# Attention with bit-linear feed-forward on 8 cores: another order for the feed-forward's vector work, for the attention's blocks and their weight loads, and for the first loads

## The chip, the cores and the metric

The kernel runs as one program on the 8 cores of one Trainium2 chip. The metric is device time in microseconds (us), taken on the slowest core; lower is better. The cores exchange no data: each of them computes two of the sixteen sequences. An engine name is used as in the profile: PE is TensorE (matmuls), PEld its weight loads, DVE is VectorE, ACT is ScalarE, POOL is GpSimd, SP is SyncE, which here only issues transfers.

## The reference, cut to what matters

The input is 16 sequences of 2048 tokens, 1024 wide. A layer of attention (16 heads of 64) on the normalised input is normalised again and added to it; then a feed-forward of two bit-linear layers (ternary weights, activations rounded to 8 bits by token) with a depthwise convolution over three tokens between them is treated in the same way.

```python
q = einsum('bsd,hde->bhse', x, wq) + bq          # x: the normalised input; k and v alike
scores = softmax(einsum('bhse,bhte->bhst', q, k) / sqrt(64))
att = einsum('bhst,bhte->bhse', scores, v) ...   # heads side by side
y = att @ wo.T + bo

def bit_linear(x, w):
    xq = round(x * 127 / max|x| of the token) / ...
    wq = clip(round(w / mean|w|), -1, 1) * ...
    return einsum('bsd,hd->bsh', xq, wq)
h = bit_linear(x, w1)                            # 1024 -> 4096
h = silu(depthwise_conv1d(h, conv_w, conv_b))    # over 3 tokens
y = bit_linear(h, w2)                            # 4096 -> 1024
# both: x + layernorm(y)
```

## The kernel before

Each core goes through its two sequences s one after the other, and each sequence through four stages. Every engine has a program of its own, written out by hand in the order in which it is to run; semaphores (`wait_ge`, `then_inc`) tie the engines together, and an engine that waits holds up all that stands behind it. Ahead of all stands `_p0` (L118 to 137), a block by itself: SP loads six small constants, POOL sets three and loads the biases `bv` and `bo`, and all engines meet behind it.

**Front** (part of `_attention`). For 16 tiles of 128 tokens: SP loads x (`load_x`, L245), DVE takes statistics (`stats`, L576), ACT normalises (L748), PE transposes, DVE copies (`x_copy`, L655), PE makes the values (`values`, L432), DVE moves them out (`v_evac`, L647). Four buffers hold x. POOL loads the weights of the values (L281, semaphore `wv_in`), then parts of wq and wk (L289). `load_x(4)` waits for `wv_in`.

**Attention**. 8 pairs of heads by 4 blocks of 512 queries give 32 blocks; a block has 16 steps of 128 keys, so 512 steps t, with k = t mod 16. At each step PE makes the scores of both heads of step t+2 (`scores`, L448), ACT takes the exponentials of step t (L760, 128x1024) into one of four buffers, and PE multiplies exponentials and values into the sums of the block (`attv_round`, L467, in psa). One extra column of ones in the value weights makes the sum of the exponentials ride along, and it makes one head's weights 65 columns wide and the other's 128. Behind the last step of a block DVE copies the two halves of psa to SBUF (`take`, L665, semaphore `taken`), and only then may PE begin the next block's sums. SP moves the two rows of sums to DRAM (`move_sums`, L252, the park) and spreads them over 64 partitions each (L258); DVE inverts them (`invert`, L590) and multiplies (`scale`, L597). Between its own steps PE also projects q and k of the next pair (`project_round`, L387; the table ROUNDS gives each k a round and a count), DVE moves these out (`qk_evac`, L613 to 621), and PE sums the squares of q and k (`squares_round`, L404), whose largest DVE takes (`largest`, L627) to bound the exponent.

In the attention of sequence 0 the quantisation of the feed-forward's weights runs as well: POOL loads 32 tiles of 1 MB twice (`load_w`, L320, two buffers in `s_wst`). On the first pass DVE adds up their magnitudes (`magnitude`, L671, two in a block); on the second it makes them ternary (`to_ternary`, L690 and L695), and POOL casts them to 8-bit floats (L326, two buffers `wf8`) and stores them (L332). Both passes of DVE stand at k = 7 and k = 13.

**Projection**. The output projection, its normalisation, the sum with x, the rounding of the activations. The change doesn't touch it, but for a semaphore count.

**Feed-forward** (`_p5_ffn`). 32 steps P of `hidden(P)` (first layer, L1136) on PE, and 11 steps later `second(W)` with W = P - 11 (second layer, L1171). Four blocks b of 512 tokens have 8 steps P each. On DVE a step has `evacuate(P)` (L1222, which empties psa and psb), the convolution's sums (`add_right` L1251, `add_left` L1257, `left_products` L1245), `absolute` (L1269 or L1266) and `maximum` (L1275) for the largest of each token, and `quantise(P - 10)` (L1298, two instructions). Each 8 steps the largest of a block is folded (`fold_max`, L1279 and L1284), transposed by PE (`max_rows`, L1180), made into scales (`scale_chain`, L1201 to L1212), spread by PE (`spread`, L1153) and copied (`spread_copy`, L1290). POOL casts (`cast`, L1427). Of two token tiles at once ACT copies the result out of psc (`copy_f`, L1373), DVE takes statistics (L1309), POOL adds x (L1446), and the sum is stored. In the tail, P from 32, there is no `hidden` left, and PE has `second` alone.

## Time and profile before

| what | us |
|---|---|
| median of 3 runs | 2697.45 |
| fastest run | 2697.42 |
| profiled execution | 2698.32 |
| span of the profiled core (core 2, the slowest) | 2696.8 |
| first exponential of sequence 0 | 130.2 |
| attention 0 ends (last `take`) | 748.7 |
| feed-forward 0, from the first matmul to the last | 876.9 to 1387.5 |
| attention 1 | 1488.7 to 2044.6 |
| feed-forward 1, to the last matmul | 2171.7 to 2676.7 |

The span runs from the first to the last instruction of the core, and 1.5 us of the execution lie outside it. PE is busy for 86% of the span, DVE for 68%, ACT for 66% and POOL for 23%; the stages differ, so each has to be read by itself.

### The profile page before, as it was taken

To read this page: it belongs to the slowest core of one execution; us is meant where nothing else is said; L and a number is where in the kernel's file an instruction comes from. 1 tells how busy PE (TensorE), PEld (TensorE's weight loads), DVE (VectorE), ACT (ScalarE), POOL (GpSimd) and SP (SyncE) were. 2 spreads that over 40 slices of the span, in tenths; PEclk is the share of its full clock that TensorE was granted. 3 is DMA by queue.
4 is the path that set the end of the run, shared out by engine and by line. 5 is a ranking of instruction groups with operands and counts; after the bars stand their busy time and mean duration, and the time that the engine had idled before them with its cause. 6 is when DMAs were issued, how large, how long until landed. Compare 5 with 4: busy or idle time off the path is not lost. (4 is left out here: it accounts for less than half of the span.)

```text
span 2696.8 us, 46170 instructions; the slowest of 8 cores (2685.0 to 2696.8 us)
## 1 busy us (share of the span) xinstructions
PE 2327.1 (86%) x14630; PEld 1043.1 (39%) x14630; DVE 1824.1 (68%) x2605; ACT 1776.2 (66%) x1812; POOL 611.1 (23%) x553
## 2 busy tenths in 40 slices
PE   4998888888775979999789899999987787999986
PEld 2443333333233434444334344444432343444432
DVE  4667777777587777887757355555546867777773
ACT  1198888888846755556221899999995676555531
POOL 1100001333355002243541000000003600232345
PEclk9999999999888989999999999999999898999998
DMA  7643333454633311121355100000012431111112
GB/s 158 111 140 130 123 126 127 147 143 139 198 117 126 118 48 55 63 76 66 96 162 105 26 14 16 17 17 17 17 48 79 141 133 47 56 63 71 64 62 78
DMA packets 76611, 238.81 MB, mean 89 GB/s; under 512 B 8032, under 2 KB 16352, under 8 KB 76128
## 3 DMA queue, kind: packets, MB, share of 16 engines
q0 software_dynamic: 41696, 126.36, 16.4%
q1 hardware_dynamic: 34688, 109.51, 11.9%
q8 instruction: 132, 2.16, 0.3%
q14 instruction: 95, 0.78, 0.1%
HBM read 210.94 MB, written 42.21 MB: 94 GB/s over the span
## 5 line engine op out<-in xcount | busy, mean ns | idle before, releaser
L760 ACT ACTIVATE s_pt<-psc,s_bnd 128x1024 bf16<-128x1024 f32 x1024 | 1065.0, 1120 | 137.1 <-PE psa L467 83.9
L467 PE MATMUL psa<-s_pt,s_vsb 64*128 64x512 bf16 (+1 forms) x4056 | 669.3, 387 | 63.5 <-DVE s_ivfm L665 62.0
L1171 PE MATMUL psc<-s_w2q,s_gact 128*128 128x512 fp8e4 x2048 | 457.9, 383 | 23.1 <-POOL s_gact L1427 14.0
L448 PE MATMUL psc<-s_qk 64*128 64x512 bf16 x2048 | 414.5, 385 | 62.9 <-ACT s_pt L760 53.7
L1382 ACT ACTIVATE s_gact<-s_hb,cb_sb,cw_sb 128x512 bf16<-128x512 bf16 x256 | 187.5, 803 | 304.7 <-DVE s_hb L1234 304.7
L387 PE MATMUL psb<-s_xn,s_xqfm 64*128 64x512 bf16 x1744 | 348.9, 379 | 12.0 <-DVE s_bnd L627 11.7
L1427 POOL CAST s_gact<-s_yi 128x1024 bf16<-128x1024 int16 x128 | 181.1, 1442 | 677.6 <-DVE s_yi L1298 677.5
L467 PEld LDWEIGHTS psa<-s_pt,s_vsb 64*128 64x128 bf16 (+1 forms) x4056 | 198.6, 100 | 289.9 <-issue 241.4
L1171 PEld LDWEIGHTS psc<-s_w2q,s_gact 128*128 128x128 bf16 x2048 | 201.7, 99 | 271.2 <-issue 36.8
L1136 PE MATMUL psa<-s_xqfm,s_w1g 128*128 128x512 bf16 x1024 | 244.5, 391 | 19.7 <-DVE s_sgb L1290 10.7
L590 DVE RECIPROCAL s_ivfm<-s_ivfm 128x512 f32<-128x512 f32 x64 | 214.2, 3346 | 41.7 <-DMA s_ivfm<-sums 41.7
L448 PEld LDWEIGHTS psc<-s_qk 64*128 64x128 bf16 x2048 | 126.8, 94 | 284.2 <-issue 255.3
L1136 PE MATMUL psb<-s_xqfm,s_w1g 128*128 128x512 bf16 x1024 | 234.0, 379 | 0.0
L627 DVE TENSOR_REDUCE s_bnd<-psb 128x1 f32<-128x512 f32 x128 | 82.5, 685 | 180.1 <-PE psb L404 179.9
L1298 DVE TENSOR_TENSOR s_yi<-s_gact,s_sgb 128x1024 int16<-128x1024 bf16 x128 | 163.3, 1317 | 13.5 <-POOL s_gact L1427 12.2
L387 PEld LDWEIGHTS psb<-s_xn,s_xqfm 64*128 64x128 bf16 x1744 | 108.9, 93 | 144.3 <-issue 127.5
L665 DVE COPY s_ivfm<-psa 65x512 f32<-65x512 f32 (+1 forms) x128 | 82.0, 680 | 120.0 <-PE psa L467 92.0
L1390 ACT ACTIVATE s_s<-s_hb,cw_sb 128x512 bf16<-128x512 bf16 x256 | 162.8, 707 | 0.0
L1136 PEld LDWEIGHTS psa<-s_xqfm,s_w1g 128*128 128x128 fp8e4 x1024 | 100.0, 100 | 140.2 <-issue 34.7
L345 POOL TENSOR_TENSOR s_bnd<-s_bnd,phalf_sb 128x1 f32<-128x1 f32 x16 | 14.4, 901 | 590.0 <-DVE s_bnd L636 590.0
L1136 PEld LDWEIGHTS psb<-s_xqfm,s_w1g 128*128 128x128 fp8e4 x1024 | 97.7, 98 | 113.3
L1222 DVE TENSOR_TENSOR s_hb<-psb,s_ivfm 128x1024 bf16<-128x1024 f32 x64 | 78.3, 1223 | 87.4 <-PE psb L1136 71.6
(128 smaller groups left out, 2767.7 us busy)
## 6 DMA issues: line engine op xcount, KB each, us to landing
s_wst<-w_t POOLq DMA_DIRECT2D x64, 1024.0 KB, 6.0
s_w1g<-w1q SPq DMA_DIRECT2D x64, 512.0 KB, 3.2
s_wst<-x SPq DMA_DIRECT2D x32, 512.0 KB, 4.1
s_ivfm<-sums SPq DMA_DIRECT2D x128, 128.0 KB, 2.9
s_xb<-x SPq DMA_DIRECT2D x32, 512.0 KB, 3.9
x2scr<-s_xb SPq DMA_DIRECT2D x32, 512.0 KB, 2.6
s_x2b<-x2scr POOLq DMA_DIRECT2D x16, 1024.0 KB, 5.2
out<-s_x2b POOLq DMA_DIRECT2D x32, 512.0 KB, 3.8
```

The costliest lines, as they stand in the source:

```text
L387: ins = t_.matmul(bank(proj), wt[rows, c0:c0 + 128], xn1[rows, dc * S + nb * 512:dc * S + (nb + 1) * 512], start=(r == 0), stop=(r == 15))
L448: ins = t_.matmul(scp[t % 2][:, h * 512:(h + 1) * 512], kbuf(p)[r, kt * 128:kt * 128 + 128], qbuf(p)[r, qb * 512:qb * 512 + 512], start=Tr ...
L467: ins = t_.matmul(acc[0:out, h * 512:(h + 1) * 512], vsb[rows, v1:v2], exps(t)[rows, h * 512:(h + 1) * 512], start=(kt == 0 and r == 0), s ...
L590: v.reciprocal(ivr[:, 1024:1536], ivr[:, 1024:1536]).then_inc(nrm)
L627: v.reduce_max(small(n // 8, n % 2 * 4 + n % 8 // 2), bank(n), AX.X).then_inc(sq_max)
L760: a.activation(exps(t), scp[t % 2][:], AF.Exp, bias=small(p, 13)).then_inc(ex)
L1136: ins = t.matmul(hps[h][:, (c - 2 * h) * 512:(c - 2 * h + 1) * 512], w1g[:, w0:w0 + 128], xqfm[:, x0:x0 + 512], start=(dc == 0), stop=(dc ...
L1171: ins = t.matmul(fps[:, f0:f0 + 512], gact[:, g0:g0 + 128], w2q[:, c * D + nb * 512:c * D + (nb + 1) * 512], start=(c == 0), stop=(c == HC ...
L1298: v.tensor_tensor(rounded(u), gview(W, u), bass.AP(sgb, pr * 256, [[512, 128], [0, 4], [1, 256]]), ALU.mult).then_inc(quant)
L1382: a.activation(gchunk(P, c), hrow(P, c, 1), AF.Identity, bias=sb["cb"][:, cc:cc + 1], scale=sb["cw"][:, 3 * cc + 1:3 * cc + 2])
L1390: ins = a.activation(s2[:, o:o + 512], hrow(P, c, 2), AF.Identity, scale=sb["cw"][:, 3 * cc + 2:3 * cc + 3])
L1427: g.tensor_copy(gview(W, u), rounded(u)).then_inc(cst)
```

## The change

There are three groups of edits.

At the start the block of constants is gone. A class `Constants` spreads its loads over the front's own queues: SP issues the first identity matrix, x tiles 0 to 3, and the other constants only then; POOL loads the value weights in two halves by columns with the biases between them, and wq and wk behind them. `load_x(4)` waits for the first half (`wv_a`). PE makes the first half of the values of tiles 0 and 1 at i = 2 and 3, then waits for the second half (`wv_b`).

In the attention the order within a block is another. The rounds of projections begin at k = 9 in place of 8; squares and `largest` move from k = 6 to 7, `qk_evac` from 2 to 4, `invert` and `scale` from 10 to 9, and `magnitude` or `to_ternary` from 7 and 13 to 1 and 12. `take` is one copy of 128x1024, and the weights of both heads are 128 columns wide. There are five buffers of exponentials, and ACT waits for the sums of step t-4. POOL's two loads of a block stand together behind the spread of the last block's sums (semaphore `moved`). `wf8` has one buffer, and the cast (`to_f8`) stands apart from the store.

In the feed-forward `quantise` stands ahead of `evacuate`, and the tail has two in a step; the largest of a block is folded at the head of its step; `spread` 1 and 2 stand behind `second` in place of ahead of it; `max_rows(3)` stands between the two token tiles of `second(22)`; and `copy_f` goes by token tile.

```diff
-    ROUNDS = [(0, 1), (1, 2), (3, 1), (4, 2), (6, 1), (7, 2), (9, 2), (11, 1), (12, 2), (14, 2)] + [(0, 0)] * 6
+    ROUNDS = {9: (0, 2), 10: (2, 2), 11: (4, 1), 12: (5, 2), 13: (7, 1), 14: (8, 2), 15: (10, 1),
+              0: (11, 1), 1: (12, 2), 2: (14, 1), 3: (15, 1)}
...
         def load_x(i):
             if i == 4:
-                sp.wait_ge(wv_in, 16)
+                if s == 0:
+                    consts.load(sp)
+                sp.wait_ge(wv_a, 16)
...
-        g.dma_start(wv.rearrange("p (dc he) -> p dc he", dc=DC),
-                    dr["wv_t"][:].rearrange("(dc p) he -> p dc he", p=128)
-                    ).then_inc(wv_in, 16)
+        for nb, done in enumerate((wv_a, wv_b)):
+            if s == 0 and nb:
+                consts.load_biases(g)
+            g.dma_start(wv.rearrange("p (dc he) -> p dc he", dc=DC)[:, :, nb * 512:(nb + 1) * 512],
+                        dr["wv_t"][:, nb * 512:(nb + 1) * 512].rearrange("(dc p) he -> p dc he", p=128)
+                        ).then_inc(done, 16)
...
+        def to_f8(u):
+            g.wait_ge(w_int, 2 * u + 2)
+            if u >= 1:
+                g.wait_ge(w_st, 16 * u)
+            g.tensor_copy(wf8[:], wr8[:], saturate=False).then_inc(w_f8)
...
-        for j in range(64):
-            if s == 0 and 1 <= j < 63:
-                load_w(j + 1)
-            if j % 8 == 6 and j < 62:
-                bound_root(j // 8 + 1)
-            if s == 0 and j >= 32:
-                store_f8(j - 32)
+        for B in range(32):
+            if s == 0:
+                if B >= 17:
+                    to_f8(2 * B - 33)
+                if B >= 1:
+                    g.wait_ge(moved, 32 * B)
+                if B >= 17:
+                    store_f8(2 * B - 33)
+                load_w(2 * B + 1)
+                if B == 16:
+                    pass
+                elif B < 31:
+                    load_w(2 * B + 2)
+            if B % 4 == 3 and B < 31:
+                bound_root(B // 4 + 1)
+            if s == 0 and B >= 16:
+                to_f8(2 * B - 32)
+                store_f8(2 * B - 32)
...
-            if t >= 4:
-                a.wait_ge(av, t - 3)
+            if t >= 5:
+                a.wait_ge(av, t - 4)
...
+    def rounded_at(P):
+        if P < 35:
+            return [P - 10] if P >= 10 else []
+        return [W for W in (2 * P - 45, 2 * P - 44) if W < NW]
...
+                if P % 8 == 1 and 17 <= P < NP + 8:
+                    absolute(P - 2)
+                    maximum(P - 2)
+                    fold_max((P - 9) // 8)
+                if P % 8 != 2 or P == 34:
+                    for W in rounded_at(P):
+                        quantise(W)
                 if P < NP:
                     evacuate(P)
+                if P == 9:
+                    absolute(7)
+                    maximum(7)
+                    fold_max(0)
                 if 1 <= P <= NP:
                     add_right(P - 1)
+                if P == 9:
+                    scale_chain(0)
...
             def copy_f(q):
-                a.wait_ge(sl, 4 * q + 4)
                 if q >= 1:
                     a.wait_ge(fin, 2 * q)
-                a.activation(fsb[:], fps[:], AF.Copy).then_inc(cpd)
+                for j in range(2):
+                    a.wait_ge(sl, 8 * q + 7 + j)
+                    a.activation(fsb[:, j * D:(j + 1) * D], fps[:, j * D:(j + 1) * D],
+                                 AF.Copy).then_inc(cpd)
```

One block of attention 0 on DVE, in the first half of the stage, from one `take` to the instruction ahead of the next (`s_ivfm` holds the sums, `s_wst` a tile of weights). Before:

```order
L665 COPY s_ivfm<-psa 65x512 [waits s0p3_norm_step,s0p3_sums_spread,s0p3_attv_done]
L665 COPY s_ivfm<-psa 128x512 [waits s0p3_attv_done]
L613 TENSOR_SCALAR s_qk<-psb,bq_sb 128x512 [waits s0p3_qk_done]
L621 TENSOR_TENSOR s_sq<-s_qk 128x512 [waits s0p3_qk_out_step,s0p3_squares_summed]
L616 TENSOR_SCALAR s_qk<-psb,bk_sb 128x512 [waits s0p3_qk_done]
L621 TENSOR_TENSOR s_sq<-s_qk 128x512 [waits s0p3_qk_out_step,s0p3_squares_summed]
L627 TENSOR_REDUCE s_bnd<-psb 128x1 [waits s0p3_squares_summed] x2
L671 TENSOR_REDUCE s_wsum<-s_wst 128x1 [waits w_raw_in0]
L590 RECIPROCAL s_ivfm<-s_ivfm 128x512 [waits s0p3_sums_spread]
L597 TENSOR_TENSOR s_attn<-s_ivfm 64x512 [waits s0p3_norm_step]
L597 TENSOR_TENSOR s_attn<-s_ivfm 64x512
L671 TENSOR_REDUCE s_wsum<-s_wst 128x1 [waits w_raw_in1]
```

And now:

```order
L700 COPY s_ivfm<-psa 128x1024 [waits s0p3_norm_step,s0p3_sums_spread,s0p3_attv_done]
L705 TENSOR_REDUCE s_wsum<-s_wst 128x1 [waits w_raw_in0]
L650 TENSOR_SCALAR s_qk<-psb,bq_sb 128x512 [waits s0p3_qk_done]
L658 TENSOR_TENSOR s_sq<-s_qk 128x512 [waits s0p3_qk_out_step,s0p3_squares_summed]
L653 TENSOR_SCALAR s_qk<-psb,bk_sb 128x512 [waits s0p3_qk_done]
L658 TENSOR_TENSOR s_sq<-s_qk 128x512 [waits s0p3_qk_out_step,s0p3_squares_summed]
L664 TENSOR_REDUCE s_bnd<-psb 128x1 [waits s0p3_squares_summed] x2
L627 RECIPROCAL s_ivfm<-s_ivfm 128x512 [waits s0p3_sums_spread]
L634 TENSOR_TENSOR s_attn<-s_ivfm 64x512 [waits s0p3_norm_step]
L634 TENSOR_TENSOR s_attn<-s_ivfm 64x512
L705 TENSOR_REDUCE s_wsum<-s_wst 128x1 [waits w_raw_in1]
```

The first magnitude has moved from behind the largest (L627 before, L664 now) to right behind the copy, and the two copies have become one.

POOL in the second half of attention 0, two tiles of weights. Before:

```order
L326 CAST s_wf_87<-s_wr_86 128x2048 [waits w_int_step,w_stored0]
L332 DMA w1q<-s_wf_87 128x2048 [waits w_f8_done]
L320 DMA s_wst<-w_t 128x4x512 [waits w_int_step]
L326 CAST s_wf_87<-s_wr_86 128x2048 [waits w_int_step,w_stored1]
L332 DMA w1q<-s_wf_87 128x2048 [waits w_f8_done]
L320 DMA s_wst<-w_t 128x4x512 [waits w_int_step]
```

And now:

```order
L334 CAST s_wf_56<-s_wr_55 128x2048 [waits w_int_step,w_stored]
L342 DMA w1q<-s_wf_56 128x2048 [waits s0p3_sums_spread,w_f8_done]
L328 DMA s_wst<-w_t 128x4x512 [waits w_int_step] x2
L334 CAST s_wf_56<-s_wr_55 128x2048 [waits w_int_step,w_stored]
L342 DMA w1q<-s_wf_56 128x2048 [waits w_f8_done]
```

One store and both loads now wait for the spread of the sums, and every cast waits for the store ahead of it.

DVE in a feed-forward at P = 9, where the first block's largest values are folded (`s_hb` holds the first layer's result, `s_acc` the largest so far). Before:

```order
L1222 TENSOR_TENSOR s_hb<-psb,s_ivfm 128x2x512 [waits p5_h_done]
L1234 COPY s_hb<-s_hal 128x4x2 [waits p5_halo_evacuated]
L1251 TENSOR_TENSOR s_gact<-s_gact,s_s_11675 128x2048 [waits p5_products_done]
L1269 TENSOR_SCALAR s_atmp<-s_gact 128x2048 [waits p5_silu_done,p5_absmax]
L1257 TENSOR_TENSOR s_gact<-s_gact,s_s_11674 128x2048 [waits p5_summed,p5_left_product]
L1245 TENSOR_SCALAR s_s_11674<-s_hb,cw_sb 128x512 [waits p5_edges_set,p5_summed]
L1245 TENSOR_SCALAR s_s_11674<-s_hb,cw_sb 128x512 x3
L1275 TENSOR_TENSOR s_acc<-s_acc,s_atmp 128x2048 [waits p5_absmax]
L1279 TENSOR_TENSOR s_acc<-s_acc 128x1024 [waits p5_absmax]
L1284 TENSOR_TENSOR s_accf<-s_acc 128x512 [waits p5_folded]
L1201 TENSOR_REDUCE s_m_11683<-psb 128x4 [waits p5_max_transposed]
```

And now:

```order
L1276 TENSOR_TENSOR s_hb<-psb,s_ivfm 128x2x512 [waits p5_h_done]
L1288 COPY s_hb<-s_hal 128x4x2 [waits p5_halo_evacuated]
L1323 TENSOR_SCALAR s_atmp<-s_gact 128x2048 [waits p5_silu_done,p5_absmax]
L1329 TENSOR_TENSOR s_acc<-s_acc,s_atmp 128x2048 [waits p5_absmax]
L1333 TENSOR_TENSOR s_acc<-s_acc 128x1024 [waits p5_absmax]
L1338 TENSOR_TENSOR s_accf<-s_acc 128x512 [waits p5_folded]
L1305 TENSOR_TENSOR s_gact<-s_gact,s_s_11633 128x2048 [waits p5_products_done]
L1255 TENSOR_REDUCE s_m_11641<-psb 128x4 [waits p5_max_transposed]
```

The convolution's sums have moved from ahead of the fold (L1279 and L1284 before, L1333 and L1338 now) to behind it.

## Rows read from the trace of the kernel before

**Rows 1.** Windows by stage: span, busy us (instructions) by engine, granted clock, DMA share, GB/s.
```profile
130.20:748.70 618.50, 527.49 (x4053) 224.13 (x4050) 437.77 (x458) 532.04 (x512) 132.92 (x131) 0.96 0.45 141
1488.70:2044.60 555.90, 509.13 (x4041) 219.06 (x4042) 288.34 (x358) 532.92 (x512) 3.83 (x7) 1.00 0.06 20
```
**Rows 2.** Waits in attention 0: us in total, times, longest.
```profile
ACT s_pt L760 <- PE psa L467: 73.2, 48, 4.6
...
PE psa L467 <- DVE s_ivfm L665: 54.4, 31, 4.0
```
**Rows 3.** All copies of `take` in attention 0: instructions, min/median/max ns, first to last start.
```profile
L665 DVE COPY s_ivfm<-psa x64: 675/677/687, 149.4 to 749.3; 65x512 f32<-65x512 f32 x32, 128x512 f32<-128x512 f32 x32
```
**Rows 4.** Timeline, one block of the first half: start, us, engine; in brackets idle before, releaser.
```profile
299.41 1.27 DVE L665 COPY s_ivfm<-psa 65x512 f32<-65x512 f32 x2
...
300.76 0.51 SPq L252 DMA_DIRECT2D sums<-s_ivfm  x2
...
302.25 14.63 ACT L760 ACTIVATE s_pt<-psc,s_bnd 128x1024 bf16<-128x1024 f32 x14 [1.22 <-PE psa L467]
...
305.62 1.09 SPq L258 DMA_DIRECT2D s_ivfm<-sums  x2
...
307.20 1.29 DVE L627 TENSOR_REDUCE s_bnd<-psb 128x1 f32<-128x512 f32 x2 [3.03 <-PE psb L404]
...
308.40 2.27 DVE L671 TENSOR_REDUCE s_wsum<-s_wst 128x1 f32<-128x2048 f32 x1
...
310.60 3.34 DVE L590 RECIPROCAL s_ivfm<-s_ivfm 128x512 f32<-128x512 f32 x1
...
314.04 1.40 DVE L597 TENSOR_TENSOR s_attn<-s_ivfm 64x512 bf16<-64x512 f32 x2
```
**Rows 5.** Timeline, the first half of a ternary pass.
```profile
588.81 1.28 DVE L690 TENSOR_SCALAR s_wst<-s_wst,swcol_sb 128x2048 f32<-128x2048 f32 x1
```
**Rows 6.** Transfers, 450 to 690 us: count, KB each, median us to landing.
```profile
s_wst<-w_t POOLq DMA_DIRECT2D x24, 1024.0 KB, 7.7
...
s_ivfm<-sums SPq DMA_DIRECT2D x24, 128.0 KB, 5.2
```
**Rows 7.** Exponentials of attention 1, 1488.7 to 1965 us, columns as in rows 3.
```profile
L760 ACT ACTIVATE s_pt<-psc,s_bnd x437: 1104/1113/1140, 1488.7 to 1964.5; 128x1024 bf16<-128x1024 f32 x146
```
**Rows 8.** Timeline, the start.
```profile
10.23 47.59 SPq L245 DMA_DIRECT2D s_wst<-x  x12
...
34.74 6.12 PE L432 MATMUL psc<-s_attn,s_xn 128*128 128x512 bf16 x16 [6.83 <-DMA s_attn<-wv_t]
...
48.09 1.22 DVE L647 TENSOR_TENSOR s_vsb<-psc,bv_sb 128x1024 bf16<-128x1024 f32 x1
```
**Rows 9.** Transfers, 0 to 60 us.
```profile
s_xqfm<-wq_t POOLq DMA_DIRECT2D x1, 512.0 KB, 25.6
s_xqfm<-wk_t POOLq DMA_DIRECT2D x1, 512.0 KB, 33.4
```
**Rows 10.** Timeline of PE in feed-forward 1, P = 10, 11 and 18.
```profile
2259.22 1.09 PE L1180 MATMUL psb<-eye_sb,s_accf 128*128 128x128 f32 x4 [8.67 <-DVE s_accf L1284]
...
2274.34 5.90 PE L1136 MATMUL psa<-s_xqfm,s_w1g 128*128 128x512 bf16 x16 [5.37 <-DVE s_sgb L1290]
...
2384.95 2.05 PE L1153 MATMUL psa<-eye_sb,s_m 128*128 128x128 f32 x8 [2.27 <-DVE s_hb L1222]
```
**Rows 11.** Timeline of DVE in feed-forward 1, P = 9.
```profile
2252.04 1.22 DVE L1251 TENSOR_TENSOR s_gact<-s_gact,s_s 128x2048 bf16<-128x2048 bf16 x1
```
**Rows 12.** Timeline of PE in the tail of feed-forward 1.
```profile
2572.78 7.07 PE L1171 MATMUL psc<-s_w2q,s_gact 128*128 128x512 fp8e4 x32
2583.89 9.88 PE L1171 MATMUL psc<-s_w2q,s_gact 128*128 128x512 fp8e4 x32 [4.05 <-POOL s_gact L1427]
...
2607.05 2.05 PE L1153 MATMUL psa<-eye_sb,s_m 128*128 128x128 f32 x8 [4.12 <-DVE s_kc L1209]
```
**Rows 13.** Timeline, the last copy.
```profile
2677.13 1.88 ACT L1373 ACTIVATE s_fsb<-psc 128x2048 f32<-128x2048 f32 x1 [20.98 <-PE psc L1171]
```

252 lines of the change are left out of this document (135 added, 117 removed).

## The prediction

> **What bounds the kernel now.** I read the stages first, then inside each stage what ends the waits of the engine that sets its pace, and last the turns at which that engine stands still. Readers should see that no engine bounds the whole. In attention 0, ACT is busy for 532.0 of 618.5 us; in attention 1 it does the same 512 exponentials with 532.9 us busy, but in 555.9 us, and there POOL and the weight tiles are absent [rows 1]. So the difference of 63 us is what the quantisation of weights costs the attention beside it. ACT's own pace is 14.63 us for 14 steps, 1.045 us a step and 16.7 us for a block of 16 [rows 4]; before, a block takes (749.3 - 149.4 - 0.7) / 31 = 19.3 us in attention 0 [rows 3].
>
> Where does ACT stand? It waits for PE's sums in psa, 73.2 us, and PE in turn 54.4 us, in all 31 turns, for `take` [rows 2]: the next block's sums may not begin until DVE has copied the last ones. The timeline of one block shows why DVE is late. It waits 3.03 us for the squares before `largest`, and from there it works without a gap: largest 1.29, magnitude 2.27, reciprocal 3.34, products 1.40, and the second magnitude [rows 4]. That leads into the next `take`. In the second half of the stage the two ternary passes make it longer, and a turn costs ACT up to 4.6 us [rows 2].
>
> In the feed-forward PE sets the pace and is stopped at known places: 8.67 us before the transposes of the first block's largest values, 5.37 us before the next `hidden`, 2.27 us at `spread` 1 (and as much at 2) [rows 10], then in the tail 4.05 us for POOL's cast and 4.12 us for the scales [rows 12].
>
> **The change, part by part.** The sum starts from the profiled execution, 2698.3 us; the median of the three runs is 0.9 us below it.
>
> *Start.* Before, x and the value weights are requested at 10.23 us, since a block of constants stands ahead, and PE gets the weights at 34.74; the first values are out at 48.09 [rows 8]. Now both requests are among the first instructions, some 8 us earlier. Half of the weights (1 MB in place of 2) let x tile 4 go. Against that, the biases lie ahead of the second half, and `v_evac` needs all of the values. The bytes in the way are the same, so what is won is the 8 us of the earlier request, and `v_evac(0)` comes at about 40 us: -8, between -5 (the biases and constants take back some of it) and -12 (x tile 4 gains more).
>
> *Attention 0.* The first magnitude goes to k = 1, into time in which DVE waited, and `qk_evac`, squares and `largest` go later by one or two steps. What follows `largest` now is reciprocal and products at k = 9, and the second magnitude at k = 12. At ACT's pace k = 9 is 9.4 us after the turn, so 9.4 + 3.34 + 1.40 + 2.27 = 16.4 us [rows 4], just inside a block of 16.7 us. DVE's total work is no obstacle: 437.8 us over 32 blocks is 13.7 us each [rows 1]. One copy in place of two costs the same (1.27 us for the pair), and the fifth buffer lets ACT run one step further while `take` is under way. This needs the sums to be there at k = 9. Before, they were parked from 300.76 to 305.62, 4.86 us [rows 4], as a load was in flight; now POOL holds its loads back until the sums have been spread, and a load of the next tile then has until k = 12 (12.5 us) to land. I take 17.0 us for a block of the first half. In the second half a ternary pass is two instructions of 1.28 us [rows 5] in place of 2.27, and `wf8` has one buffer: each cast waits until the store before it has landed. The second store of a block stands behind two loads of 1 MB, of which one takes 7.7 us [rows 6], so I let it land some 3 us into the next block, where the ternary pass at k = 1 waits for the cast. `qk_evac` at k = 4 absorbs most of that. I take 17.6 us. To this I add, as estimates, 4 us for block 16 (two ternary passes in one place, one of them 2.6 us too many, and the mean) and 5 us for the last blocks, beside whose sums SP loads x (less than one load's 7.7 us). 16 x 17.0 + 16 x 17.6 + 9 = 563 us against 618.5: -56. The bounds: -84 if every block ran at ACT's 16.7 (32 x 16.7 = 534), and -20 if a block came to 18.7, since then only some of the turn's wait would be gone. I stand nearer to the first, because the block shown has the room, and only its order was wrong [rows 4].
>
> On this point the Trainium skill speaks against the change. At the start wq and wk, issued within 2 us of each other on POOL's queue, land 25.6 and 33.4 us after issue [rows 9]: the later one waits for the earlier. "DMA: Bandwidth & Descriptors", section "Queues, rings and completion order", says that each DMA engine keeps a ring for a queue row and drains it in turn with other rows, packet by packet; so a store behind two loads of its own row waits, while the sums on SP's row would share with loads. By that rule the store is late, as in the 17.6 above; if it passed the loads, a block of the second half would come to 17.2, and the sum would be 6 us lower. The same rule says that the sums need not wait for loads to end, which the 4.86 us for two rows of sums doesn't bear out [rows 4].
>
> *Attention 1.* No weights are quantised here; 437 exponentials from 1488.7 to 1964.5 make 17.46 us a block over 27 blocks [rows 7]. The fifth buffer, the projections behind the scores at k = 0 and one copy for two act here too. The floor is 16.7; I take 16.85: 27 x 0.61 = -16.5, from -20 (the floor) to -5 (if only the turn's wait is shortened).
>
> *Feed-forward, in each sequence.* At P = 9 the fold no longer stands behind three steps of the convolution's sums, of which the first takes 1.22 us [rows 11], so `max_rows` comes 3 x 1.22 = 3.7 us earlier, and at P = 10 the copy of the scales stands ahead of three more, of which one is half as long: 3 us earlier. After a standstill of 5.37 us the next 16 matmuls took 5.90 us [rows 10], and some of that goes with the standstill. Together -8, at most the whole 8.67 + 5.37. At P = 18 and 26 the fold is at the head of its step, and `spread` stands behind `second`, which covers the 2.27 us [rows 10] and a like wait before `max_rows`: -4.5 each. In the tail, from 2572.78 [rows 12] to the last matmul at 2676.7, PE has 12 `second` of 6.9 us (7.07 with the end of its last matmul), 82.9 us of work in 103.9. Two quantisations in a step, ahead of all else, remove the 4.05 us and the slow matmuls behind it (9.88 in place of 7.07); `max_rows(3)` between two tiles hides most of the 4.12 us; and the copy by tile halves the two waits that stand before the last groups of four. I take 12 of the 21 us. 8 + 9 + 12 = -29. The last copy of 1.88 us [rows 13] is done by half when the matmuls end, -0.9. Two sequences: -60. The bounds are -20, if quantisations ahead of `evacuate` only move the waits to `hidden` (which needs psa and psb emptied), and -91 if all named waits vanish.
>
> *At nothing.* Value weights of 128 columns for 65: a matmul still streams 512 columns, and only a quarter of PE's weight loads in an attention, some 1014 of 4050, get wider. They lie beside matmuls; were they bare and twice as long, it would be 1014 x 55 ns (224.13 us / 4050) = 56 us in each attention [rows 1]. `to_f8` apart from `store_f8` adds no instruction. `x` tiles and projections are as before.
>
> The sum: 2698.3 - 8 - 56 - 16.5 - 60 = 2557.8, on the median's footing **2557 us**.
>
> **The rivals.** (A) *The quantisation still sets the block of attention 0.* The loads now start later in a block (behind park and spread), so a pass may wait for its tile as long as `take` waited before, and that stage stays at 618.5. For it: a load takes 7.7 us here, a spread 5.2 [rows 6]. Against it: one load per pass, two buffers, and queues that are idle more than half of the time (0.45 DMA share) [rows 1]. 2557 + 56 = 2613. Chance 0.12.
>
> (B) *The feed-forward's waits only change places*, 10 us won in each of the two in place of 30: 2557 + 38 = 2595. Quantisation ahead of `evacuate` puts 2.3 us before PE's next bank; `second`, 6.9 us, covers it. 0.08.
>
> (C) *Slower: in the second half the weights become a chain.* Take, park, spread, two loads, pass: each now waits for the one before it. At the prices of a busy queue it is 1.27 + 4.86 + 5.2 + 7.7 + 7.7 + 2.6 = 29.3 us for a block [rows 4 to 6], for 16 blocks 16 x (29.3 - 19.3) = +160 on attention 0, while nothing is won in its first half: 2557 + 56 + 160 = 2773. It decides once a block of that half takes more than 19.3 + 84 / 16 = 24.6 us, which eats the 84 us of all other parts. Against it, the two loads overlap, and the first pass needs only its tile of the block before. 0.03.
>
> (D) *Every block at ACT's pace* (-84 and -20), the start at -12 and the feed-forward at -35 each: 2698.3 - 84 - 20 - 12 - 70 - 0.9 = 2511. 0.08.
>
> (E) *It doesn't do what it says*: the order of DVE isn't what holds `take`, but PE's own queue, and the turns stay; with the feed-forward at half, 2660 to 2700. The 3.03 us idle on DVE and the gapless stretch behind it [rows 4] speak against it. 0.03.
>
> **How the numbers follow.** My forecast has 0.66, with its own terms' scatter 2530 to 2585. The range takes in A, B and D whole: 2510 to 2618; C, E and tails, together under 0.2, are left out. What a measurement of this kernel can tell from no change is about 2%, 54 us: faster means under 2643.5. Forecast, A, B and D lie there, and some of the tails are on the other side: faster 0.92, within 2% 0.05, slower 0.03.
>
> **What the profile of the changed kernel would show.** Blocks of attention 0 of 17.0 and 17.6 us and of attention 1 of 16.9, with ACT's waits for psa nearly gone; park below 2 us and no load in flight beside it; the first values out at 40 us; no stop over 5 us at P = 10 and 11, none at P = 18 and 26, and 92 us from the last `hidden` to the last matmul. I am wrong if DVE waits for `w_raw` or POOL's cast at k = 1 or 12 for more than about 1 us a block, or if the reciprocal waits for the sums at k = 9.

## The result and the profile after

The changed kernel takes 2630.8 us (median; 2629.8 to 2633.9), against 2697.5 for the kernel before in the same comparison. The ratio is 0.9753, 95% interval 0.9734 to 0.9772, so it is 67 us faster. Medians here and below leave out the executions in which half or all of the chip ran longer at a lower granted clock (down to 0.80, mean of a core, in place of 0.96). The forecast was 2557, 141 us faster, with a range of 2510 to 2618: the direction was right, the size about twice too large, and the time lies outside the range. The profiled execution has core 6 as its slowest, with 2627.8 us; the eight cores lie between 2614.6 and 2627.8.

The stages of core 6, as windows, answer to [rows 1]; the columns are those. The third row is feed-forward 1 to the end.

```profile
123.30:720.70 597.40, 515.27 (x4053) 219.81 (x4052) 450.64 (x427) 530.01 (x512) 130.11 (x131) 0.96 0.45 145
1446.00:1987.60 541.60, 498.57 (x4045) 215.52 (x4046) 286.57 (x327) 526.25 (x513) 3.83 (x7) 1.00 0.06 21
2114.70:2627.80 513.10, 465.69 (x2352) 215.30 (x2352) 381.96 (x537) 264.76 (x321) 152.61 (x112) 0.96 0.20 72
```

Attention 0, from the first exponential on, is still 56 us longer than attention 1, nearly as much as before. To compare stages on all cores I took from both traces, for each core, the starts of the first and the last copy of `take` in each attention. "Middle" is from the last copy of attention 0 to the first of attention 1 (projection 0, feed-forward 0, front 1), "end" is from the last copy to the end of the span. Means of the eight cores, us:

| | first exponential | first copy | attention 0 | middle | attention 1 | end | span |
|---|---|---|---|---|---|---|---|
| before | 128.8 | 147.9 | 598.2 | 757.3 | 536.3 | 652.1 | 2691.8 |
| changed | 122.3 | 144.8 | 568.4 | 745.3 | 521.9 | 640.5 | 2620.8 |
| difference | -6.5 | -3.1 | -29.8 | -12.0 | -14.4 | -11.6 | -71.0 |
| forecast | -8 | -8 | -56 | -30 | -16.5 | -30 | -141 |

Half of the shortfall is in the two feed-forwards (36 us), the rest in attention 0 (26 us) and the start (5 us). Only attention 1 came out near its number, and the experiments show that this was by accident.

*Attention 0.* Waits from the first exponential to the last copy, core 6 (us in total, times, longest), answering to [rows 2]:

```profile
ACT s_pt L801 <- PE psc L477: 94.3, 71, 32.0
...
PE psa L500 <- DVE s_ivfm L700: 39.1, 31, 5.2
...
DVE s_wst L724 <- DMA s_wst<-w_t: 15.1, 11, 4.8
```

ACT's wait for the sums in psa (73.2 us before) is gone from the list. In its place stands a wait for the scores in psc: 94.3 us, of which 32.0 are those before the first exponential. The kernel before has that wait too (core 2):

```profile
ACT s_pt L760 <- PE psc L448: 39.6, 30, 31.0
```

Inside the stage ACT's two waits together thus fall only from 82 us (73.2 + 8.6) to 62. PE still waits for `take` in all 31 turns, 39.1 us for 54.4. The copies answer to [rows 3]; (720.7 - 147.5) / 31 is 18.5 us a block:

```profile
L700 DVE COPY s_ivfm<-psa x32: 1214/1218/1226, 147.5 to 720.7; 128x1024 f32<-128x1024 f32 x32
```

One block of the first half, for [rows 4]:

```profile
271.06 1.22 DVE L700 COPY s_ivfm<-psa 128x1024 f32<-128x1024 f32 x1
...
272.35 0.51 SPq L257 DMA_DIRECT2D sums<-s_ivfm  x2
...
273.89 1.09 SPq L263 DMA_DIRECT2D s_ivfm<-sums  x2
...
279.80 1.45 POOL L328 DMA_DIRECT2D s_wst<-w_t  x2 [16.30 <-DMA s_ivfm<-sums]
280.81 1.29 DVE L664 TENSOR_REDUCE s_bnd<-psb 128x1 f32<-128x512 f32 x2 [2.64 <-PE psb L431]
282.01 3.34 DVE L627 RECIPROCAL s_ivfm<-s_ivfm 128x512 f32<-128x512 f32 x1
...
285.46 1.40 DVE L634 TENSOR_TENSOR s_attn<-s_ivfm 64x512 bf16<-64x512 f32 x2
286.89 2.29 DVE L705 TENSOR_REDUCE s_wsum<-s_wst 128x1 f32<-128x2048 f32 x1
289.76 1.23 DVE L700 COPY s_ivfm<-psa 128x1024 f32<-128x1024 f32 x1 [0.59 <-PE psa L500]
```

The mechanism of the forecast is there: the sums are parked in 1.54 us (272.35 to 273.89) in place of 4.86, the reciprocal follows `largest` at once, and the second magnitude ends ahead of the copy. But DVE still waits 2.64 us for the squares, which now stand on PE a step later, at k = 7. The magnitude ahead of `qk_evac` isn't what makes them late: in attention 1, where there is none, `qk_evac` and `largest` start as long behind the copy as here (medians of all cores 3.39 and 8.0 us in both). This block takes 18.7 us. The fifteen blocks of the first half average 17.6 on this core (17.4 on the best), forecast 17.0, which is what a block of attention 1 takes with the same order.

At the turn into the second half three things come together (DVE and PE, core 6):

```profile
434.30 1.23 DVE L729 TENSOR_SCALAR s_wr<-s_wst 128x2048 int8<-128x2048 f32 x1 [1.85 <-POOL s_wf L334]
...
436.81 0.61 PE L500 MATMUL psa<-s_pt,s_vsb 64*128 64x512 bf16 x2 [5.16 <-DVE s_ivfm L700]
...
441.47 1.29 DVE L724 TENSOR_SCALAR s_wst<-s_wst,swcol_sb 128x2048 f32<-128x2048 f32 x1 [4.81 <-DMA s_wst<-w_t]
```

Two ternary passes with a cast between them put the copy 5.16 us late; PE, which had no matmul from 432 us on, then runs its pairs in 0.61 to 0.66 us in place of 0.39 to 0.41; and the next pass waits 4.81 us for its tile. The slow pairs go with the granted clock (columns of [rows 1]), which was 1.00 at 431 us, is 0.50 (1.2 GHz) from 434 to 440 us and 1.00 again at 441:

```profile
438.00:439.00 1.00, 1.00 (x8) 0.45 (x6) 0.00 (x0) 0.63 (x1) 1.00 (x1) 0.50 0.74 262
```

Blocks 16 and 17 take 23.5 and 22.3 us, where the forecast had 4 us more than 17.6 for one of them. The fourteen blocks behind them average 18.8 (18.4 on the best core), forecast 17.6.

*Start.* Timeline, for [rows 8]: first request of x, first values with the second half of their weights, first values out.

```profile
1.50 1.99 SPq L250 DMA_DIRECT2D s_wst<-x  x4
...
36.70 5.30 PE L460 MATMUL psc<-s_attn,s_xn 128*128 128x512 bf16 x16 [2.03 <-DMA s_attn<-wv_t]
...
39.54 1.23 DVE L684 TENSOR_TENSOR s_vsb<-psc,bv_sb 128x1024 bf16<-128x1024 f32 x1 [5.35 <-PE psc L460]
```

The values are out at 39.5, as forecast (40), and the first exponential comes 6.5 us earlier. But in block 0 on this core:

```profile
131.34 2.29 DVE L705 TENSOR_REDUCE s_wsum<-s_wst 128x1 f32<-128x2048 f32 x1 [11.80 <-DMA s_wst<-w_t]
```

The first magnitude, now at k = 1, stands in front of `qk_evac` and waits 11.80 us for the very first tile. Block 0, from exponential to copy, takes 24.2 us here in place of 19.1, and the first copy is where it was.

*Attention 1.* ACT's last 78 exponentials are one row:

```profile
1907.80 78.63 ACT L801 ACTIVATE s_pt<-psc,s_bnd 128x1024 bf16<-128x1024 f32 x78
```

That is 1.008 us a step. My floor of 1.045 us [rows 4] was no floor: the timeline joins exponentials between which ACT stands still for less than about 0.15 us, and the row of 14 holds several such stops. From start to start, the records of either kernel have 0.996 us in the steps without a stop (medians at k = 0, 9, 10 and 15 of attention 1), which is 15.9 us a block.

*Feed-forward 1.* PE's stops at P = 10, 11, 18 (twice) and in the tail, for [rows 10, 12]:

```profile
2198.92 1.09 PE L1232 MATMUL psb<-eye_sb,s_accf 128*128 128x128 f32 x4 [5.37 <-DVE s_accf L1338]
...
2211.07 4.44 PE L1186 MATMUL psa<-s_xqfm,s_w1g 128*128 128x512 bf16 x12 [2.40 <-DVE s_sgb L1344]
...
2315.20 3.61 PE L1186 MATMUL psb<-s_xqfm,s_w1g 128*128 128x512 bf16 x16 [1.70 <-DVE s_m L1255]
...
2327.63 3.61 PE L1186 MATMUL psa<-s_xqfm,s_w1g 128*128 128x512 bf16 x16 [1.01 <-DVE s_sgb L1344]
...
2521.76 5.30 PE L1221 MATMUL psc<-s_w2q,s_gact 128*128 128x512 fp8e4 x16 [3.00 <-POOL s_gact L1499]
...
2578.41 11.94 PE L1221 MATMUL psc<-s_w2q,s_gact 128*128 128x512 fp8e4 x42 [7.33 <-ACT s_fsb L1444]
```

The first two went from 8.67 and 5.37 to 5.37 and 2.40. At P = 18 other waits took the place of the old ones: PE now waits 1.70 us for the scales to be read out of psb and 1.01 for their copy, where it was 1.67 and 2.27. And the tail has a wait it didn't have, 7.33 us (9.03 in feed-forward 0). On core 2 the part with `hidden` became 13 and 10 us shorter (11 on the mean of the cores), the tail not at all: from the last `hidden` to the last `second` 105.2 and 103.8 us before, 105.2 and 104.0 now. What PE waited for is on POOL and ACT:

```profile
2567.66 2.89 POOL L1499 CAST s_gact<-s_yi 128x1024 bf16<-128x1024 int16 x2 [1.21 <-DVE s_yi L1352]
2570.51 6.58 POOL L1518 TENSOR_TENSOR s_x2b<-s_x2b,s_fsb 128x1024 f32<-128x1024 f32 x2
...
2577.24 1.94 ACT L1444 ACTIVATE s_fsb<-psc 128x1024 f32<-128x1024 f32 x2 [20.76 <-POOL s_x2b L1518]
```

ACT may not copy the next tiles out of psc until POOL has added x to the last ones, and that sum stood behind casts of tiles that PE wasn't to need for a while. The last copy of all, by tile, takes 1.02 us behind the last matmul, for 1.88 [rows 13].

### The profile page after: what moved, and what is told of

It reads as the page before. It is cut to its first block and busy times, and to the rows that moved or that the text cites. A ratio compares the mean times of both kernels' runs of the same rounds, so it can differ in the third digit from the quotient of the medians.

```text
span 2627.8 us, 46130 instructions; the slowest of 8 cores (2614.6 to 2627.8 us)
## 1 busy us (share of the span) xinstructions
PE 2302.0 (88%) x14634; PEld 1033.6 (39%) x14634; DVE 1848.4 (70%) x2541; ACT 1768.7 (67%) x1828; POOL 617.2 (23%) x555
## 5 line engine op out<-in xcount | busy, mean ns | idle before, releaser
L500 PE MATMUL psa<-s_pt,s_vsb 64*128 64x512 bf16 x4056 | 668.3, 382 | 60.3 <-DVE s_ivfm L700 50.7
L500 PEld LDWEIGHTS psa<-s_pt,s_vsb 64*128 64x128 bf16 x4056 | 188.0, 94 | 340.7 <-issue 310.3
L627 DVE RECIPROCAL s_ivfm<-s_ivfm 128x512 f32<-128x512 f32 x64 | 214.2, 3347 | 33.4 <-DMA s_ivfm<-sums 33.2
L664 DVE TENSOR_REDUCE s_bnd<-psb 128x1 f32<-128x512 f32 x128 | 82.6, 686 | 110.3 <-PE psb L431 109.8
L700 DVE COPY s_ivfm<-psa 128x1024 f32<-128x1024 f32 x64 | 78.2, 1222 | 100.2 <-PE psa L500 80.2
L1468 ACT ACTIVATE s_gact<-s_gact 128x2048 bf16<-128x2048 bf16 x64 | 121.3, 1895 | 25.2 <-DVE s_gact L1311 25.2
L355 POOL TENSOR_TENSOR s_bnd<-s_bnd,phalf_sb 128x1 f32<-128x1 f32 x16 | 8.8, 552 | 528.7 <-DVE s_bnd L673 528.6
```

The costliest lines, as they stand in the source:

```text
L500: ins = t_.matmul(acc[:, h * 512:(h + 1) * 512], v_weights(t, h, rows), exps(t)[rows, h * 512:(h + 1) * 512], start=(kt == 0 and r == 0), ...
L627: v.reciprocal(ivr[:, 1024:1536], ivr[:, 1024:1536]).then_inc(nrm)
L1468: a.activation(grp(P), grp(P), AF.Silu).then_inc(silu)
```

## The experiments

Theories at the outset: in the feed-forward's tail, POOL's order; in block 0, the first tile; in attention 0, the single `wf8` buffer with its late casts. Rivals: a tail bound by quantisation itself, and a DVE that is simply full. Medians are in us, ratios against the kernel before in the same comparison; intervals are about 0.002 to each side unless given. Stage lengths are means of eight cores as in the table above, each from one profiled execution. The edits are cut to the lines that matter. The traces of ffn_old, one_a_step and add_first, whose attention is as changed, have 569.9 to 571.0 us for attention 0 and 521.5 to 521.7 for attention 1, against 568.4 and 521.9 in the table; so 2 or 3 us in attention 0 show nothing.

**ffn_old.** The feed-forward of the kernel before in the changed kernel; the edit takes back the whole of the feed-forward's diff.

> The changed kernel with the feed-forward of the kernel before (the semaphore counts at its borders adapted); start and attention as changed. If the feed-forward's part is worth what the two traces show on one core (13.0 us between the last copy of attention 0 and the first of attention 1, 12.8 us behind attention 1), the time is 2630.8 + 26 = 2657. If it is worth the 60 us of the prediction and the loss lies wholly in attention 0, it is 2691.

Measured: 2653.8, ratio 0.9837; middle 756.4, end 652.8. The feed-forward's part is worth 23 us in all, 11 to 12 in each sequence, in place of 60.

**one_a_step.**

```diff
         def rounded_at(P):
-            if P < 35:
-                return [P - 10] if P >= 10 else []
-            return [W for W in (2 * P - 45, 2 * P - 44) if W < NW]
+            return [P - 10] if 10 <= P < 10 + NW else []
```

> The changed kernel with one quantisation and cast a step in the tail, as before, in place of two; all else as changed. Theory POOL: the two-a-step order only exchanges waits, its early casts being what delays the sum with x; the time stays within 6 us of 2630.8. Rival: the two-a-step order won what the tail won, and with one a step the tail is again as long as before: 2630.8 + 2 x 9 = 2649.

Measured: 2617.3, ratio 0.9701 (0.9680 to 0.9722). Both expectations missed: with one quantisation a step the kernel is 13 us faster, end 630.5 for 640.5. The sum with x now comes in time (POOL and ACT, core 6):

```profile
2556.01 6.59 POOL L1516 TENSOR_TENSOR s_x2b<-s_x2b,s_fsb 128x1024 f32<-128x1024 f32 x2
...
2565.42 1.02 ACT L1442 ACTIVATE s_fsb<-psc 128x1024 f32<-128x1024 f32 x1 [15.25 <-PE psc L1219]
```

ACT's copy is released by PE and no longer by POOL. So the two-a-step order of the tail, which the forecast valued at a gain, is a cost of 10 us in feed-forward 1; the rest of the feed-forward's edits are worth 21.6 there (652.1 to 630.5).

**add_first.** In the tail POOL makes the sum ahead of its casts; two quantisations a step stay.

```diff
             for P in range(NP + LAG + 3):
+                if P >= 37 and P % 4 == 1:
+                    residual((P - 17) // 4)
                 for W in rounded_at(P):
                     cast(W)
...
-                if P >= 17 and P % 4 == 1:
+                if 17 <= P < 37 and P % 4 == 1:
```

> The changed kernel, but in the tail of the feed-forward (P = 37 and 41) POOL makes the sum with x before the casts of that step in place of after them. Theory POOL: the last wait of the tail, 9.0 us in feed-forward 0 and 7.3 us in feed-forward 1, comes from the sum with x, which stands behind casts of tiles that PE needs only later, and holds the copy out of psc. Then both waits go nearly whole: 2630.8 - 14 = 2617 (2614 to 2620). Rival: the tail is bound by quantisation and casts themselves, and PE then waits as long for the casts that now stand behind the sum: 2628 to 2632.

Measured: 2622.1, ratio 0.9716, a little above the 2614 to 2620 of the theory; end 630.6, middle 743.7. The order on POOL alone brings feed-forward 1 to the same 630.6 as one_a_step. That settles the wait: sums behind casts, and not quantisation. In feed-forward 0 the tail became 10 us shorter as well (105.2 to 95.2, last `hidden` to last `second`, mean of the cores), but the middle only 1.6: from the last `second` to the first exponential of attention 1 it now takes 108.2 us in place of 99.6. POOL, which has the last sums of this feed-forward to finish before its part of the front, waits there 8.8 us for a store to land and 4.3 for the load behind it (core 6). That fits a front that waits for POOL and not for the last matmul; no run separates the two.

**mag0_late.**

```diff
-            if s == 0 and k == 1 and t < T // 2:
+            if s == 0 and k == (9 if t < 16 else 1) and t < T // 2:
                 magnitude(t // 16 * 2)
```

> The changed kernel, but the first magnitude of block 0 stands at k = 9 in place of k = 1; all other blocks as changed. Theory first tile: DVE stands 7.6 to 11.8 us in block 0 for the first weight tile, so that q and k of the next pair, their squares and the scores behind them come late; that eats on the slowest cores what the start won. Then the first copy comes 4 to 8 us earlier on them, and the time is 2624 (2622 to 2627). Rival: the block waits for something else, as the weights of the next projections: 2630 to 2632.

Measured: 2627.6, ratio 0.9738. Block 0 is back at 18.9 us on all cores and the first copy at 141.0 (144.8 as changed, 147.9 before), so the theory of the first tile stands. Attention 0 reads 571.8, which is 1 to 2 us above the three traces named at the head of this section. The time is 3 us below the changed kernel's, and the intervals overlap; so the gain is shown in block 0 and only likely at the end.

**pt4.** Four buffers of exponentials in place of five.

```diff
-        return pt[:, (t % 5) * 1024:(t % 5) * 1024 + 1024]
+        return pt[:, (t % 4) * 1024:(t % 4) * 1024 + 1024]
...
-            if t >= 5:
-                a.wait_ge(av, t - 4)
+            if t >= 4:
+                a.wait_ge(av, t - 3)
```

> The changed kernel with four buffers of exponentials in place of five, ACT waiting for the sums of step t-3; all else as changed. It is also the footing for the run with two wf8 buffers. If the fifth buffer is what shortened attention 1 by 14 us (its last five blocks went from 16.7 to 16.1 us, below the pace that I took for ACT's floor), these go back, and attention 0 loses somewhat too: 2645 to 2655. If the order of the blocks did it, the buffer costs nothing: 2630 to 2634.

Measured: 2675.6, ratio 0.9892 (0.9845 to 0.9939), far above both expectations: 45 us of the 67 go with one buffer. Attention 1 takes 549.7 us, 28 more than as changed and 13 more than before: without the buffer the new order makes attention 1 slower. Waits of ACT in attention 1 (core 6):

```profile
ACT s_pt L801 <- PE psa L500: 20.6, 30, 1.4
```

The wait for the sums is back in the turns; with five buffers the same view has none.

**buffer_only.** The kernel before, with the fifth buffer and, for the room, one `wf8` buffer; the edit is that of pt4 read backwards, and each cast now waits for the store ahead of it.

> The kernel before with one edit: five buffers of exponentials in place of four, ACT waiting for the sums of step t-4, and for the room one wf8 buffer in place of two. Theory buffer: what both attentions won comes from this buffer, 28 us in attention 1 and 16 us in attention 0 with the new order; with the old one it is worth about as much: 2698 - 44 = 2654 (2645 to 2665). Rival: the buffer is worth that only where the new order stretches the turn (with four buffers this order was 13 us slower in attention 1); with the old order it gives at most the floor of 16.7 us a block in attention 1 and little in attention 0: 2675 to 2692.

Measured: 2654.5, ratio 0.9827, the number of the first theory. Attention 0 takes 576.3 (598.2 before), attention 1 515.3 (536.3 before), with the old order:

```profile
L665 DVE COPY s_ivfm<-psa x64: 674/682/689, 1472.1 to 1987.4; 65x512 f32<-65x512 f32 x32, 128x512 f32<-128x512 f32 x32
```

As changed the same view of core 6 shows 522 us between these copies. So the buffer wins 22 and 21 us in the two attentions, the single `wf8` buffer included, and the new order then loses 7 in attention 1.

**wf8_two.** Two `wf8` buffers with four buffers of exponentials; to be read against pt4.

```diff
-            if u >= 1:
-                g.wait_ge(w_st, 16 * u)
-            g.tensor_copy(wf8[:], wr8[:], saturate=False).then_inc(w_f8)
+            if u >= 2:
+                g.wait_ge(w_st[u % 2], 16 * (u // 2))
+            g.tensor_copy(final(u), wr8[:], saturate=False).then_inc(w_f8)
```

> The changed kernel with two wf8 buffers, as before, for which one buffer of exponentials is given up (four); to be read against the run with four of these and one wf8. Theory single buffer: the casts wait for stores that stand behind two loads, slip into the next block, hold the ternary pass (7 to 9 us on DVE) and lie beside DVE's passes, which they slow (15 us in the second half). Then attention 0 is 15 to 24 us shorter than with four buffers alone. Rival, a full DVE: the second half of attention 0 is bound by DVE's own chain, and the buffer changes it by less than 5 us.

Measured: 2677.3, ratio 0.9912 (0.9866 to 0.9958); attention 0 586.4 against 584.8. My theory of the single buffer falls: in pt4 POOL's casts wait some 60 us for stores, here not at all, and nothing is won. (There was room for this with four buffers of exponentials only; the second half's blocks behind the turn take 18.7 us with four and 18.6 with five.)

**ungate.** Loads and stores no longer wait for the sums.

```diff
-                if B >= 1:
-                    g.wait_ge(moved, 32 * B)
```

> The changed kernel, but POOL's loads and stores of weight tiles don't wait for the spread of the sums; they go as soon as their buffers are free. If the wait costs (DVE stands 5 us in the first half and 10 us in the second for tiles that come late, and the stores with them), attention 0 is some 10 us shorter: 2621. If it pays, the sums are parked beside a load again (4.9 us in place of 1.5) and the reciprocal at k = 9 waits for them: attention 0 is 0.3 to 1 us a block longer, 2640 to 2660.

Measured: 2663.6, ratio 0.9839 (0.9773 to 0.9904); its runs scatter from 2649 to 2667, so the stage is the better measure: attention 0 595.5 for 568.4, 27 us longer, on core 6 nearly all in the first half (19.3 us a block). The block shows why:

```profile
203.68 0.51 SPq L257 DMA_DIRECT2D sums<-s_ivfm  x2
...
207.75 1.20 SPq L263 DMA_DIRECT2D s_ivfm<-sums  x2
...
215.13 3.35 DVE L625 RECIPROCAL s_ivfm<-s_ivfm 128x512 f32<-128x512 f32 x1 [3.40 <-DMA s_ivfm<-sums]
```

The park takes 4.07 us beside loads, and the reciprocal at k = 9 waits 3.40 us for the sums. The wait on `moved` pays, as the second theory said (the time lies a little above its range).

**tern_k5.** In the second half the first ternary pass stands behind `qk_evac`.

```diff
-            elif s == 0 and k == 1 and t > T // 2 + 16:
-                to_ternary(t // 16 * 2 - 32)
             if k == 4 and p + 1 < NPAIR:
...
+            if s == 0 and k == 5 and t > T // 2 + 16:
+                to_ternary(t // 16 * 2 - 32)
```

> The changed kernel, but in the second half of attention 0 the first ternary pass of a block stands behind the evacuation of q and k (k = 5) in place of ahead of it (k = 1). Theory order: the pass at k = 1, late by its wait for the cast, pushes q and k, PE's squares and the scores behind them back, 27 to 30 us of ACT's waits in the second half; then these shrink by half or more and the time is 2615 to 2620. Rival, a full DVE: the chain from one copy to the next is as long in either order, 2627 to 2633.

Measured: 2631.8, ratio 0.9733 (0.9688 to 0.9779); attention 0 567.3. No difference: the place of the pass isn't what holds the second half.

**thin_pass.** The first instruction of a ternary pass on 16 columns; the weights stay unscaled.

```diff
-            v.tensor_scalar(raw(k), raw(k), sb["swcol"][:, u // 16:u // 16 + 1], 1.0,
+            v.tensor_scalar(raw(k)[:, 0:16], raw(k)[:, 0:16], sb["swcol"][:, u // 16:u // 16 + 1], 1.0,
```

> The changed kernel, but the first of the two instructions of each ternary pass works on 16 columns in place of 2048, so the weights aren't scaled and the output differs; waits and signals are as before. Theory full DVE: in the second half of attention 0, DVE's chain from copy to copy sets the block (18.7 us on the slowest core), and some 49 us of it are taken away over 16 blocks; blocks come to 17.2 and the time to 2606 (2600 to 2615). Rival: the turn is set by the transfers (spread, loads, stores) that each pass waits for; then it stays within 5 us, 2626 to 2632.

Measured: 2619.1, ratio 0.9698, between the ranges of the two expectations; attention 0 556.3, 12 us shorter, for some 39 us of work taken from DVE. DVE's work is a part of the second half's limit, about 0.3 us for each one taken away, and not the whole.

**thin_cast.** POOL's cast on 64 columns; the quantised weights are wrong.

```diff
-            g.tensor_copy(wf8[:], wr8[:], saturate=False).then_inc(w_f8)
+            g.tensor_copy(wf8[:, 0:64], wr8[:, 0:64], saturate=False).then_inc(w_f8)
```

> The changed kernel, but POOL's cast of the ternary weights takes 64 columns in place of 2048 (the rest of the buffer is set to zero once, so the quantised weights are wrong and the output differs). Theory beside: casts that fall beside DVE's passes and products slow these by 15 us in all and hold them for another 8; then attention 0 is 12 to 23 us shorter, 2608 to 2619. Rival: DVE's own work is what counts and its slowed instructions lie in time that it would wait anyway: 2627 to 2633.

Measured: 2637.0, ratio 0.9767, above the ranges of both; attention 0 570.6. Casts beside DVE's passes do slow these (the first instructions of the 32 passes take 52 us together as changed, 41 here), but without them nothing is won. Of the two the rival stands.

**both_mended.** One quantisation a step, the sum first, and the first magnitude at k = 9: the three edits above.

> The changed kernel with three amendments together: one quantisation and cast a step in the tail, the sum with x ahead of the casts from P = 37, and the first magnitude of block 0 at k = 9. If their gains add up (11.3, part of 8.3, 2.3 us): 2614 to 2618. If sum-first gains nothing once there is one cast a step, and a later start of the loads gives back what block 0 wins: 2618 to 2621.

Measured: 2615.3, ratio 0.9686. The time lies in the range for gains that add up, but one a step and the sum first cure the same wait in feed-forward 1 and don't add up there (end 630.6, as with either alone).

**buffer_gate.** buffer_only, and in each block the first of POOL's two loads waits for the sums.

```diff
+            if s == 0 and j % 2 == 0 and j >= 2:
+                g.wait_ge(moved, 16 * j)
             if s == 0 and 1 <= j < 63:
                 load_w(j + 1)
```

> The kernel before with two edits: the fifth buffer of exponentials (as in the run with the buffer alone, 2654.8 us), and POOL's next load of a weight tile waiting in each block for the spread of the last block's sums. Theory gate: holding the loads back is worth 25 us in attention 0 whatever the order around it is (so much was lost, all in the first half, when the changed kernel ran without it); then the time is 2630 (2625 to 2638), and of the changed kernel's gain in the attentions nothing is due to its order. Rival: the gate pays only where the reciprocal comes early, at k = 9; with the old order, where it stands at k = 10, it changes little: 2648 to 2656.

Measured: 2655.6, ratio 0.9839; attention 0 577.3 for 576.3 without. The rival stands. The edit does hold the loads back: in the first half the sums are parked in 1.66 us (median) in place of 4.88. But with the old order the reciprocal hardly waits for them either way (0.04 us a block in buffer_only, mean of the first half; none here), while with the new one it waits 1.39 us in ungate and none as changed.

**old_order.** The changed kernel with the old order within a block, and one quantisation a step. The edit restores ROUNDS, the steps of squares, `qk_evac`, `largest`, `invert`, magnitudes and ternary passes, and with them POOL's old alternation of loads and stores; start, fifth buffer, one held-back load in each block, single copy and wide weights stay.

> The changed kernel with the order of the kernel before inside the attention's blocks (projections, squares, evacuations, largest, reciprocal, magnitudes and ternary passes at their old steps), but with its start, its fifth buffer, its loads behind the sums, its one copy and its weights 128 columns wide; and with one quantisation a step in the feed-forward's tail. Theory order: the new order is a cost; attention 1 takes 515 us as with the buffer alone (522 as changed), attention 0 some 551 (568 as changed), and the time is 2596 (2590 to 2605). Rival: the order pays in attention 0, and what attention 1 lost against the buffer alone comes from the wide weights or the one copy: 522 and 568 or more, and 2619 or more.

Measured: 2608.7, ratio 0.9665 (0.9647 to 0.9682). Attention 1 takes 513.7, so the wide weights and the single copy cost nothing and the order costs 8 us there. Attention 0 takes 576.7 for 568.4 (or 570 to 571 in the other traces with that order), so there it gains 6 to 8. The theory was right for attention 1 and wrong for attention 0.

**order_each.** both_mended, with the old order in attention 1 alone (each condition by s).

> The changed kernel with the three amendments together (one quantisation a step, the sum with x first, first magnitude at k = 9; 2615.7 us), and in attention 1 alone the old order within a block. Theory: the new order won 8 us in attention 0, where weight passes share DVE, and lost 8 in attention 1, where there are none; then attention 1 falls from 522 to 514 us and the time to 2608 (2605 to 2610). Rival: what the old order won in the run with it everywhere came from the start or the feed-forward, and attention 1 stays at 520 or more: 2613 to 2617.

Measured: 2609.0, ratio 0.9658 (0.9637 to 0.9679); attention 1 513.6, attention 0 570.7. The two effects are separate. Blocks show where they lie. In attention 0 the new order takes 17.6 us a block of the first half (old_order 17.9) and 18.6 for the last fourteen (19.1), but 46.4 for the two blocks of the turn (39.4), so the turn gives back more than half of its gain. In attention 1 the steps k = 12 and 13 take 1.50 and 1.19 us as changed and 1.08 and 1.01 with the old order, of which k = 1 and 2 give back a part; ACT waits there for scores (9.9 us in 27 stops of the changed kernel, core 6). No run moves these projections or the turn alone. With old_order, from which it can't be told, this is the fastest kernel of the study with the reference's outputs, 22 us below the changed one and 92 below the one before.

## Why the prediction was wrong

What is missing of the forecast (74 us on the median, 70 on the mean of the cores) lies in three terms: feed-forward (36), attention 0 (26), start (5). A fourth, the buffer, was put at nothing; without the 43 us that it won the miss would have been far larger.

*The step "at nothing".* The fifth buffer was mentioned as letting ACT run a step further, without a term, and the order of the blocks was given all of -56 and -16.5. Measured, the buffer is worth 22 and 21 us (buffer_only), two thirds of the whole gain. The profile had it in the open: ACT waited for psa in the turns, 73.2 us [rows 2], and I traced that wait to `take` and to DVE's order behind it, and didn't ask what another buffer does to a wait of four steps' depth. `av` counts steps whose sums are made, so with four buffers the exponentials of k = 4 wait for the sums of k = 0, the first behind `take`, and with five only those of k = 5 do (`av` at t - 4 means the sums of step t - 5, and not of t - 4 as I wrote ahead of the prediction). In attention 1 this shows in the records: from start to start the exponentials of k = 4, 5 and 6 take 1.43, 1.09 and 1.17 us before and 1.00 each in buffer_only (means of the eight cores, first 26 blocks). That is 0.69 us a turn and 21 us in 31 turns, all that the buffer won there. What failed with it is the floor of 16.7 us a block: it was no pace of ACT, but a mean over 14 steps with such stops in them, and ACT's pace of 0.996 us a step is 15.9 a block with four buffers as with five.

*The order of the blocks in attention 0.* "17.0 us for a block of the first half", "17.6" for the second: measured 17.4 to 17.6 and 18.4 to 18.8, and 23.5 and 22.3 for the turn between them. Beside the buffer, order and held-back loads are worth 6 to 8 us of the 30; neither is worth anything without the other (ungate, buffer_gate). The reason that I gave for the loads was right, and the sums are parked in 1.5 us. But DVE stands idle for 2.6 us at the same place as before (3.03), since the squares moved back with `largest`. The reason that I gave for the second half, the single `wf8` buffer, was wrong (wf8_two). A full DVE is a part of it (thin_pass), its order isn't (tern_k5), POOL's casts aren't (thin_cast). What sets the rest is open. The store behind two loads was late: it lands 5.4 us after its issue, the block's other store after 2.3 (medians, core 6), and the casts waited 31 and 28 us in all for stores. That agrees with the rule of "DMA: Bandwidth & Descriptors" in the Trainium skill, section "Queues, rings and completion order", by which a DMA engine takes the work of one queue row in the order of its ring. The 6 us that the forecast gave to this lateness were not there (wf8_two).

*Attention 1.* -16.5 against -14.4 is luck, a right number for a wrong reason: -21 by the buffer, +7 to +8 by the order. The forecast also counted only 27 of the blocks; the last ones, from 16.6 to 16.0 us each, gave 3 of the 14.4.

*Start.* The mechanism and the size were right to the first exponential (-6.5 for -8). What was overlooked is that a magnitude at k = 1 of block 0 waits for a tile whose load is issued behind all of the front's. This was the forecast's own sign of being wrong (DVE waiting for `w_raw` at k = 1).

*Feed-forward.* "Two quantisations in a step, ahead of all else, remove the 4.05 us and the slow matmuls behind it; I take 12 of the 21 us": measured 0. The step named what they remove and not what POOL then does; one_a_step and add_first show the sum with x behind the casts. With one a step the tail is 93.7 us in feed-forward 1 (2496.1 to 2589.8 on core 2), near the forecast's 92. The part at P = 9 and 10 gave 6 of 8 us, and that at P = 18 and 26 little of 9, as new waits of 1.70 and 1.01 took the old ones' place. This was rival (B), 10 us in each sequence, at a chance of 0.08.

Rival (A), that attention 0 gains nothing, came half true, and for a reason of its own. (B) was nearly right, and together they make 62 of the missing 74 us; I had let each stand alone in the range. (C) and (D) fell: no half of blocks of 24.6 us, and attention 0 far from ACT's pace. (E) fell in the main: the order of DVE is worth 6 to 8 us in attention 0, though PE's wait for `take` stays in every turn.

## What to carry to other kernels

Where an engine waits for a buffer to come free, try one buffer more by itself before moving any instruction: here it was one wait and 2 KB a partition, and worth more than all of the reordering of the attention. An operation that is brought forward on an in-order engine takes its own wait with it; look at the first time that it runs, when nothing has been loaded, and at what then queues behind it on the next engine (the casts before the sum). And a sum of terms that lean on the same engines should have a case in which several fall short together.
